# Keys and values in the drain of the first block, one product for four heads' maxima, and one maximum over two banks of row scores

### What does this kernel compute?

```python
q = (query @ Wq).reshape(b, sq, 32, 16).transpose(0, 2, 1, 3)     # query is x after the first block, 2 x 256 tokens
k = (key @ Wk).reshape(b, sk, 8, 16).transpose(0, 2, 1, 3)        # key and value are the context, 2 x 512 tokens
v = (value @ Wv).reshape(b, sk, 8, 16).transpose(0, 2, 1, 3)
k = jnp.repeat(k, 4, axis=1)                                      # four query heads share one key head
v = jnp.repeat(v, 4, axis=1)
probs = jax.nn.softmax(jnp.einsum('bhqd,bhkd->bhqk', q, k) * scale, axis=-1)
out = jnp.einsum('bhqk,bhkd->bhqd', probs, v)
```

### What does the change do?

Key and value products move into the drain of the first block, into its banks; the parts of the keys are made and stored there, and the first three sets of keys are loaded back there. The four products that turn one head's maxima become one with 12 columns, and ScalarE writes all four heads' rows with a mask that leaves each head its own three; the score product has 108 rows in place of 99. One maximum covers both banks. Copies of x's turned tiles are shared by two engines, and the query loop is reordered.

```diff
 # SyncE, end of the first block
             for s in range(3, SLOTS):
                 slot(Slot(s, GROUPS - 1), True)
+            sp.wait_ge(early.k_part3, NB)
+            sp.dma_start(early.k_parts_d.rearrange("j p t -> p j t"), early.k_parts[:]).then_inc(early.k_out, 16)
+            sp.wait_ge(early.ones_set, RING)
+            sp.wait_ge(early.k_out, 16)
+            for kv in range(RING):
+                load_keys(sp, early, kv)
             sp.wait_ge(vec_step, V["ln"])
 # SyncE, start of the second block
             sp.dma_start(ident_b[:], A["ident_b"]).then_inc(const_in, 16)
-            sp.wait_ge(part3_done, NB)
-            sp.dma_start(k_parts_d.rearrange("j p t -> p j t"), k_parts[:]).then_inc(k_out, 16)
...
+            sp.dma_start(head_mask[:], A["head_mask"]).then_inc(const_in, 16)
 # VectorE, drain
-            for s in range(CUT):
-                slot(Slot(s, GROUPS, GROUPS - 1, False))
+            slot(Slot(0, GROUPS, GROUPS - 1, False))
+            key_rest(0)
+            slot(Slot(1, GROUPS, GROUPS - 1, False))
+            key_last(0)
+            slot(Slot(2, GROUPS, GROUPS - 1, False))
+            key_rest(1)
+            slot(Slot(3, GROUPS, GROUPS - 1, False))
             dve.wait_ge(out_added, TT * (GROUPS + 1))
...
                 step(nc.vector.tensor_scalar(x_acc[:, t, :], x_acc[:, t, :], mv[:, t, 0:1], rs[:, t:t + 1],
                                              ALU.subtract, ALU.mult), "ln" if t == TT - 1 else None, wait=False)
+            key_last(1)
 # TensorE, drain
+            out_proj(GROUPS - 1, U - 3)
+            keys(0)
+            within(GROUPS - 1, U - 1)
+            out_proj(GROUPS - 1, U - 2)
+            keys(1)
+            sums(GROUPS - 1, False)
+            out_proj(GROUPS - 1, U - 1)
+            values_of(0, tr_ps)
+            values_of(1, y_ps)
 # ScalarE, attention
             def max_row(kv, s, h):
-                act.wait_ge(mT_ready, REP * kv + h + 1)
-                nc.scalar.copy(q_st[s][ROWS:ROWS + 3, h, :], odd_ps[ROWS:ROWS + 3, :]).then_inc(m_row_done, 1)
+                act.wait_ge(mT_ready, kv + 1)
+                rows = slice(ROWS, ROWS + MROWS)
+                nc.scalar.activation(q_st[s][rows, h, :], odd_ps[rows, :], ACT.Copy, scale=head_mask[rows, h:h + 1]
+                                     ).then_inc(m_row_done, 1)
 # VectorE, attention
             def row_max(kv, s, n):
                 t, m = n // 2, n % 2
-                for i in range(2):
-                    dve.wait_ge(smax_ready, 16 * kv + 2 * n + i + 1)
-                    nc.vector.tensor_reduce(nmax[:, s, t, 2 * m + i:2 * m + i + 1], max_ps[:, i, :], AX.X, ALU.max,
-                                            negate=True).then_inc(smax_done, 1)
+                dve.wait_ge(smax_ready, 16 * kv + 2 * n + 2)
+                nc.vector.tensor_reduce(nmax[:, s, t, 2 * m:2 * m + 2], max_ps[:], AX.X, ALU.max,
+                                        negate=True).then_inc(smax_done, 2)
 # TensorE, attention
-            pe.wait_ge(const_in, 32)
+            pe.wait_ge(const_in, 3 * 16)
             turn(x_acc, xT_ready, 4)
...
+            def max_rows(kv, s, first=False):
+                pe.wait_ge(m_split, 5 * kv + 5)
...
                 for t in range(TT):
-                    ins = nc.tensor.matmul(odd_ps[ROWS:ROWS + 3, t * P:(t + 1) * P], m_parts[:, s, t, h, :],
-                                           ident_b[:], start=True, stop=True)
+                    ins = nc.tensor.matmul(odd_ps[ROWS:ROWS + MROWS, t * P:(t + 1) * P],
+                                           m_parts[:, s, t].rearrange("p h j -> p (h j)"), ident_b[:],
+                                           start=True, stop=True)
...
             for n in range(8):
                 row_scores(0, 0, n, 1)
-            for h in range(REP):
-                max_row(0, 0, h, True)
-                row_scores(1, 1, h, 1)
+            row_scores(1, 1, 0, 1)
+            max_rows(0, 0, True)
+            for n in range(1, REP):
+                row_scores(1, 1, n, 1)
+            pe.wait_ge(rest_done, KD)
             scores(0, 0, 0)
...
-                    if rest and n in range(2, 6):
-                        max_row(kv + 1, s1, n - 2)
+                    if rest and n == 3:
+                        max_rows(kv + 1, s1)
                 turn_pv(kv)
```

More of the change, by code:

```diff
@@ L56 @@
 WR = 3
+TERMS = ((0, 0), (0, 1), (1, 0), (1, 1), (0, 2), (2, 0))
+ROWS = len(TERMS) * AD
+MROWS = 3 * REP
 def decoder_program(nc, A):
@@ L81, in __init__, with load_keys @@
         self.ctxT, self.wk, self.wv, self.wq = place(CT), place(KVW), place(KVW), place(D)
+        self.k_parts = ctx.enter_context(nc.sbuf_tensor("k_parts", [P, 3, CT], BF16))
+        self.v_tok = ctx.enter_context(nc.sbuf_tensor("v_tok", [P, CT // P, KVH, 2 * AD], F32))
+        self.k_st = [ctx.enter_context(nc.sbuf_tensor(f"k_st{i}", [P, CT], BF16)) for i in range(RING)]
+        self.k_parts_d = nc.dram_tensor("k_parts_d", [3, KVW, CT], BF16).ap()
+        self.ones_set = ctx.enter_context(nc.semaphore("ones_set"))
+        self.k_ready = ctx.enter_context(nc.semaphore("k_ready"))
+        self.v_ready = ctx.enter_context(nc.semaphore("v_ready"))
+        self.k_part1 = ctx.enter_context(nc.semaphore("k_part1"))
+        self.k_rest = ctx.enter_context(nc.semaphore("k_rest"))
+        self.k_part2 = ctx.enter_context(nc.semaphore("k_part2"))
+        self.k_part3 = ctx.enter_context(nc.semaphore("k_part3"))
+        self.v_done = ctx.enter_context(nc.semaphore("v_done"))
+        self.k_out = ctx.enter_context(nc.semaphore("k_out"))
+        self.st_in = [ctx.enter_context(nc.semaphore(f"st_in{i}")) for i in range(RING)]
+def load_keys(sp, early, kv):
+    slot = kv % RING
+    for i, (_, kj) in enumerate(TERMS):
+        sp.dma_start(early.k_st[slot][AD * i:AD * (i + 1)], early.k_parts_d[kj, kv * AD:(kv + 1) * AD]
+                     ).then_inc(early.st_in[slot], 16)
 def ssm_block(nc, A, x_acc, early):
@@ L305, in _ @@
             nc.gpsimd.memset(minus_half[:], -0.5).then_inc(pool_step, 1)
+            for k_st in early.k_st:
+                nc.gpsimd.memset(k_st[:], 1.0).then_inc(early.ones_set, 1)
+            nc.gpsimd.memset(early.v_tok[:, :, :, AD:2 * AD], 1.0).then_inc(early.v_done, 1)
             pool.wait_ge(pool_step, 1)
@@ L556, in _, with key_parts @@
                 back(Slot(s, GROUPS - 1), last=True)
-            for s in range(CUT):
-                front(Slot(s, GROUPS, GROUPS - 1, False))
+            def key_parts(b):
+                cols = slice(b * CS, (b + 1) * CS)
+                act.wait_ge(early.k_ready, b + 1)
+                nc.scalar.copy(early.k_parts[:, 0, cols], proj_ps[b][:]).then_inc(early.k_part1, 1)
+                act.wait_ge(early.k_rest, b + 1)
+                nc.scalar.copy(early.k_parts[:, 1, cols], conv_acc[:, b, :]).then_inc(early.k_part2, 1)
+            front(Slot(0, GROUPS, GROUPS - 1, False))
+            key_parts(0)
+            front(Slot(1, GROUPS, GROUPS - 1, False))
+            key_parts(1)
+            for h, ps in enumerate((tr_ps, y_ps)):
+                act.wait_ge(early.v_ready, h + 1)
+                nc.scalar.copy(early.v_tok[:, 4 * h:4 * h + 4, :, 0:AD],
+                               ps[:].rearrange("p (c k d) -> p c k d", c=4, k=KVH)).then_inc(early.v_done, 1)
         @block.vector
@@ L787, in _, with key_rest, key_last @@
                 slot(Slot(s, GROUPS - 1), True)
-            for s in range(CUT):
-                slot(Slot(s, GROUPS, GROUPS - 1, False))
+            def key_rest(b):
+                dve.wait_ge(early.k_part1, b + 1)
+                nc.vector.tensor_tensor(conv_acc[:, b, :], proj_ps[b][:], early.k_parts[:, 0, b * CS:(b + 1) * CS],
+                                        ALU.subtract).then_inc(early.k_rest, 1)
+            def key_last(b):
+                cols = slice(b * CS, (b + 1) * CS)
+                dve.wait_ge(early.k_part2, b + 1)
+                nc.vector.tensor_tensor(early.k_parts[:, 2, cols], conv_acc[:, b, :], early.k_parts[:, 1, cols],
+                                        ALU.subtract).then_inc(early.k_part3, 1)
+            slot(Slot(0, GROUPS, GROUPS - 1, False))
[5 more added lines that the diff above has]
+            slot(Slot(3, GROUPS, GROUPS - 1, False))
             dve.wait_ge(out_added, TT * (GROUPS + 1))
@@ L974, in _, with keys, values_of @@
                 slot(Slot(s, GROUPS - 1))
-            for s in range(CUT):
-                slot(Slot(s, GROUPS, GROUPS - 1, False))
+            def keys(b):
+                pe.wait_ge(early.loaded, 4 * 16)
+                if b == 0:
+                    pe.wait_ge(conv_done, (U + 2) * GROUPS + 1)
+                else:
+                    pe.wait_ge(gate_done, U * GROUPS + 1)
+                for k in range(KD):
+                    ins = nc.tensor.matmul(proj_ps[b][:], early.wk[:, k, :], early.ctxT[:, k, b * CS:(b + 1) * CS],
```

(123 more changed lines are left out.)

### What does the profiler show before the change?

The page is one execution under the profiler, slowest core; times in us unless marked ns, Lnnn a source line. Parts: engine busy times, 40 slices in busy tenths (PEclk is TensorE's granted clock), DMA queues, the critical chain, the costliest instruction groups (busy, mean ns, idle before and its releaser), DMA issues. The chain is left out here.

```text
span 1104.8 us, 19017 instructions
## 1 busy us (share of the span) xinstructions
PE 1005.2 (91%) x5842; PEld 713.0 (65%) x5842; DVE 835.4 (76%) x1356; ACT 612.8 (55%) x1054; POOL 409.2 (37%) x322
## 2 busy tenths in 40 slices
PE   5589999999999999999999999999687988878995
PEld 4477877877888787787787878777351333235442
DVE  6898898979989989997998998886537778424413
ACT  4587667577575766757757576673021566710200
POOL 0046446535645654653564565466200010000000
PEclk9899999999999999999999999999795899998998
DMA  5644443543443443354344345521028211000000
GB/s 176 212 144 149 160 133 125 170 132 131 145 152 114 161 161 129 121 178 131 127 150 151 115 161 161 225 62 37 4 83 309 85 44 43 1 1 0 1 1 38
DMA packets 45888, 127.70 MB, mean 116 GB/s; under 512 B 7328, under 2 KB 13088, under 8 KB 45088
## 3 DMA queue, kind: packets, MB, share of 16 engines
q1 hardware_dynamic: 45856, 127.29, 34.8%
HBM read 123.46 MB, written 3.80 MB: 115 GB/s over the span
## 5 line engine op out<-in xcount | busy, mean ns | idle before, releaser
L819 PE MATMUL proj_ps<-h_hi,w_hi 128*128 128x512 f32 x568 | 229.8, 405 | 0.2 <-DVE w_lo L597 0.2
L607 DVE SCALAR_TENSOR_TENSOR conv_acc<-proj_ps,conv_w,conv_acc 128x510 f32<-128x510 f32 (+2 forms) x237 | 176.8, 746 | 61.3 <-ACT conv_acc L396 37.6
L819 PE MATMUL proj_ps<-h_hi,w_lo 128*128 128x512 f32 x568 | 222.3, 391 | 0.0
L819 PE MATMUL proj_ps<-h_lo,w_hi 128*128 128x512 f32 x568 | 222.0, 391 | 0.0
L321 POOL TENSOR_TENSOR y_tmp<-y_tmp,gate 128x512 f32<-128x512 f32 x64 | 130.2, 2034 | 224.4 <-DVE y_tmp L646 224.4
L396 ACT ACTIVATE conv_acc<-proj_ps,conv_b,conv_w 128x512 f32<-128x512 f32 x79 | 61.4, 777 | 163.3 <-PE proj_ps L819 162.9
L597 DVE TENSOR_TENSOR w_lo<-w_raw,w_hi 128x512 fp32r<-128x512 f32 x144 | 137.2, 975 | 12.4 <-ACT w_hi L388 12.4
L819 PEld LDWEIGHTS proj_ps<-h_hi,w_lo 128*128 128x128 f32 x568 | 106.9, 188 | 23.9
L819 PEld LDWEIGHTS proj_ps<-h_hi,w_hi 128*128 128x128 f32 x568 | 107.1, 188 | 22.2 <-issue 1.2
L819 PEld LDWEIGHTS proj_ps<-h_lo,w_hi 128*128 128x128 f32 x568 | 107.2, 189 | 20.2
L314 POOL TENSOR_TENSOR off_mat<-off_mat,cb_off 128x512 f32<-128x512 f32 x64 | 82.8, 1295 | 60.6 <-DVE cb_off L673 60.6
(11 more groups left out here) (242 smaller groups left out, 1643.8 us busy)
## 6 DMA issues: line engine op xcount, KB each, us to landing
w_raw<-in_w_main SPq DMA_DIRECT2D x72, 512.0 KB, 3.3
m_mat<-acs_rows SPq DMA_DIRECT2D x64, 512.0 KB, 5.2
wo_raw<-in_w_out SPq DMA_DIRECT2D x32, 512.0 KB, 3.5
off_mat<-exp_acs SPq DMA_DIRECT2D x64, 256.0 KB, 4.2
w<-in_w SPq DMA_DIRECT2D x2, 3072.0 KB, 16.8
q_st<-q_parts_d SPq DMA_DIRECT2D x48, 64.0 KB, 2.2
early_space<-in_ctxT SPq DMA_DIRECT2D x1, 2048.0 KB, 8.5
k_st<-k_parts_d SPq DMA_DIRECT2D x48, 32.0 KB, 1.8
```

What stands on the lines that cost most here:

```text
L607: ins = nc.vector.scalar_tensor_tensor(acc[:, :, k:], src[:, :, :SEQ - k], conv_w[:, col, KC - 1 - k], acc[:, :, k:], ALU.mult, ALU.add)
L819: ins = nc.tensor.matmul(ps[:], w[:, n % WR, k, :], h[:, k, :], start=k == 0 and i == 0, stop=k == KD - 1 and i == 2)
```

### How long did it take before?

| | |
|---|---|
| time, median of 3 (lowest to highest) | 1110.14 us (1108.4 to 1112.03) |
| profiled execution | 1106.6 us, span 1104.8 us |
| TensorE (PE) busy | 1005.2 us, 91% |
| VectorE (DVE) busy | 835.4 us, 76% |
| ScalarE (ACT) busy | 612.8 us, 55% |
| row maxima, L1269 on DVE | 128 of 512 elements, 82.4 us |
| products that turn the maxima, L1457 on PE | 128, 13.1 us |
| copies of the turned rows, L1274 on DVE and L1190 on ACT | 16 of 696 ns and 16 of 578 ns |

### What was expected?

It took the kernel to be bound by TensorE's work after the drain and, in the attention, by waits alternating between TensorE and VectorE. Losses, mainly 7 us in the opening, less gains summed to about 8 us slower: 1118 us, range 1108 to 1125.

### Did it help?

The kernel now needs 1.1% more time.

| | before | after |
|---|---|---|
| time, median | 1109.27 us | 1121.26 us |
| lowest to highest, 4 runs each | 1106.61 to 1112.03 us | 1119.82 to 1124.56 us |
| ratio, 95% interval | | 1.0112 [1.0087, 1.0136] |
| VectorE busy | 835.4 us | 814.8 us |
| TensorE instructions | 5842 | 5746 |

The change is 12 us slower, though VectorE is busy 20.6 us less and TensorE has 96 instructions fewer. The two profiled executions stand 18 us apart (1106.6 and 1124.56 us, the lowest of one kernel beside the highest of the other), so the trace is read stretch by stretch.

The account below looks back on a forecast made before the run.

Parts of the forecast that it names:

- the opening: Eight pairs of products and joint maximum before the first head: 2.3 us each against 1.36 us, costing about 7 us.
- the seventh: Seventh head of the attention: 1 us gained.
- The main cause: In the attention, the joint maximum must wait for both products, and the next products must wait for it.
- What the joint instruction saves: One maximum over both banks was estimated at 1.22 us, from 2277 ns for 2048 elements.
- The stretch from there to the first product with the values: After the opening's eight pairs: one product for the maxima gives back 3 us, the next three pairs take 2 us.
- The steady heads: Eight steps of 1.9 us plus extras make 15.6 us a head against 15.2 us: 2 us lost over five heads.
- The first head: First head of the attention, still partly cold: costs 1 us.
- The drain's gain: TensorE loses about 17 us of work, but SyncE's key loads delay the identities: only 0 to 1 us gained.
- The way to the other side: Opening keeps full clock, heads become TensorE-bound near 14 us without serial maxima: 1103 us; chance of faster 0.2.

### Why was the prediction right, and where its sum was off?

The forecast was 8 us slower, 1118 us; measured were 12 us, 1121.26 us beside 1109.27 us (1110.30 us in the runs that belong to the experiments). The cause was as forecast, and one term was much too small. Read from the two profiles, the terms of the sum come to about 15 us in place of 8: 7.1 us in the opening, 1.3 us gained behind it, 7.9 us in five heads, 1.9 us in the seventh, 0.5 us gained ahead of the opening. These profiles lie 18 us apart and the medians 12 us, so how much of each term stands in the medians is not shown.

- **The main cause, that the joint maximum makes products and maximum take turns, held.** Before, each bank of row scores was released by its own maximum, so one bank was filled while the other was reduced. With one maximum over both, the next products wait for all of it and it waits for both products. On the unchanged kernel this edit alone cost 19.4 us (1129.68 us beside 1110.30 us); taken out of the changed kernel it gave back 18.5 us (1102.77 us). TensorE's idle time for the maxima is 25.9 us in the changed kernel, 5.4 us with this edit taken out, and 2.7 us in the kernel before. That the change as a whole lost 12 us and not more is due to its other parts, which without the joint maximum were 7.5 us faster than the kernel before.
- **What the joint instruction saves is small and off the path.** One over 1024 elements takes 1225 ns, forecast at 1.22 us; two over 512 elements run back to back in 1.29 us. VectorE gained 4.0 us in 64 steps, in a stretch where it stood idle for 55.5 us. The Trainium skill's page "Perfetto Trace Analysis", section "Optimizing Scalar/DVE Operations", says that grouping can improve throughput where the engine is saturated, and that breaking instructions up may let work finish sooner where an unsaturated engine makes others wait. For the heads the trace agrees: before, VectorE was busy 60.0 of 75 us from 875 to 950 us, and grouping lost. In the opening VectorE was near saturation, busy 10.2 of the 10.84 us, and grouping lost there too, since the overlap went with it.
- **The opening was sized right.** Its eight steps, each a pair of products of row scores and their maximum, were forecast 7 us longer and took 17.9 us in place of 10.84 us. The stretch from there to the first product with the values was forecast about 1 us shorter and was 1.3 us shorter.
- **The steady heads were mis-sized, the largest miss of the sum.** A head was forecast at 15.6 us, from eight steps of 1.9 us and 0.4 us of extras; it takes 16.62 us, and 15.2 us before. Six steps take 1.99 us. The other two take 2.33 us, because ScalarE now writes all four rows of maxima between exponentials and TensorE waits 0.72 us in each for the exponential behind them; the forecast does not name these copies. They replace a wait of 1.31 us a head for VectorE's copies in the kernel before. In these profiles five heads cost 7.9 us instead of 2 us, 1.4 us of it in one head of 18.0 us whose clock fell (granted 0.91 from 910 to 930 us). Why these terms were missed is read from the trace; no run takes the copies back by themselves. The wait in a head of the kernel before:

```profile
901.59 0.60 PE L1467 MATMUL sc_ps<-q_st,k_st 99*128 99x512 bf16 x2 [1.31 <-DVE q_st L1274]
```

The timeline of a head in the kernel after:

```profile
900.24 1.22 DVE L1325 TENSOR_REDUCE nmax<-max_ps 128x2 f32<-128x1024 f32 x1 [0.77 <-PE max_ps L1473]
...
901.52 0.60 PE L1473 MATMUL max_ps<-k_st,q_st 96*128 96x512 bf16 x2 [0.28 <-DVE nmax L1325]
...
902.49 1.25 ACT L1264 ACTIVATE q_st<-odd_ps,head_mask 12x512 bf16<-12x512 f32 x2 [2.17 <-PE odd_ps L1483]
...
903.76 1.02 ACT L1269 ACTIVATE probs<-sc_ps 128x1024 f32<-128x1024 f32 x1
...
904.81 1.25 ACT L1264 ACTIVATE q_st<-odd_ps,head_mask 12x512 bf16<-12x512 f32 x2
...
904.84 0.64 PE L1508 MATMUL pv_ps<-probs,v_kv 128*32 128x256 f32 x8 [0.72 <-ACT probs L1269]
```

- **Two smaller terms missed as well.** The first head was forecast 1 us longer and was level, from its first product with the values to its turn. The seventh was forecast 1 us shorter and was 1.9 us longer in this profile (14.41 us in place of 12.50 us), with TensorE's clock lower in part of it (granted 0.85 over the head) and two waits for exponentials of 1.42 and 1.15 us.
- **The drain's gain was rightly forecast not to arrive.** The work fitted into the gaps, but SyncE stores the key parts and issues 18 key loads before it loads the identities and the mask that the turn of x needs. TensorE idled 15.97 us, came back at half clock, and the first maximum came 0.5 us earlier, counted from the last step of the first block's layer norm (forecast: 0 to 1 us). With the key loads moved behind the identities and nothing else changed, the kernel took 1109.81 us, 11.4 us less. With the joint maximum taken out as well it took 1090.88 us, 19.4 us less than the kernel before.
- **The way to the other side did not come.** It was that the opening keeps the full clock and the heads fall to about 14 us. In the opening the granted clock fell to 0.50, and the heads stayed bound by the turns that the two engines take.

Not settled: the last 130 to 136 us differ by up to 5 us between profiles of kernels that are the same there; what causes this was not measured. Nor was the drain run apart from the one product for the maxima, and the masked copies on ScalarE were not run apart at all. The 19.4 us belong to all of these together; 13.4 us of them lie ahead of the first maximum.

### What carries over to other kernels?

When two engines pass a pair of buffers to and fro, merging the consumer's two instructions into one turns overlap into alternation: add product, handover and reduction into one step, and compare that with the slower engine's own time before counting what the merged instruction saves. Work moved into a gap is gained only if what follows can start, so look at what else the next wait needs and at all that its queue must issue first. An engine with idle time can still delay the path if the new work is put in front of what the path waits for, so moving work to it may only move the wait.

### What did the runs show of the hardware?

The masked copy of 12 rows takes ScalarE 672 ns, the plain copy of 3 rows took 578 ns; each has 512 elements a row. After 15.97 us without work TensorE turned x at half clock (eight records in 1.97 us, granted 0.53 from 804 to 812 us); after 3.73 us, with the key loads behind the identities, it still had its full clock (1.09 us, granted 1.00 from 790 to 810 us). With the joint maximum taken out as well the gap was 4.13 us: the first eight products again took 1.09 us, but the clock then fell (granted 0.57 from 797 to 800 us), and the next four took 0.99 us in place of 0.60 us. SyncE needs 8.21 us to issue 18 loads in both orders.
